# All pairwise products on one core: 16 KB pieces, and 9 of 16 steps made on VectorE from v v^T

## What was changed

A step covers 8 batches and the full 128 rows; a partition holds 16 consecutive rows i of one batch, so that a set of 8 batches is one 2 MB store with 16 KB pieces, in 8 slots of 2 MB. Of the 16 steps of a set, TensorE and ScalarE make 7 (one matmul of 128 rows each, evicted by ScalarE). VectorE makes 9 without a matmul: it takes the spread of x straight from PSUM, and multiplies it by x_i and by rows of v v^T that stand in SBUF ("gram"), in one instruction. These rows are made once in the head stage: GpSimd repeats v^T, TensorE makes five groups of products between head groups 3 to 6, and ScalarE evicts them. The first four passes have one set each.

```diff
-    SLOTS = 4
+    SLOTS = 8
...
-    TILE = 64
-    TILES = P // TILE
-    BLOCK = TILE // K
-    SET = BLOCK * TILES
+    SET = P // K
+    ROWS = B // SET
     SETS = 2
     PER_CHUNK = CHUNK // SET
-    PASSES = [((1, 0),), ((2, 0),)]
-    PASSES += [((1, g), (2, g)) for g in range(1, PER_CHUNK)]
-    PASSES += [((c, g), (c + 1, g)) for c in range(3, CHUNKS - 1, 2) for g in range(PER_CHUNK)]
-    PASSES += [((CHUNKS - 1, g), (CHUNKS - 1, g + 1)) for g in range(0, PER_CHUNK, 2)]
+    PASSES = [((1, g),) for g in range(PER_CHUNK)]
+    PASSES += [((c, g), (c + 1, g)) for c in range(2, CHUNKS, 2) for g in range(PER_CHUNK)]
     LAST = len(PASSES) - 1
-    RUN = 8
+    RUN = 16
     RUNS = F // RUN
-    STORES = SETS * TILES
-
-    UNITS = RUN // 2
-    PAIR = 2
+    GRAM_STEPS = 9
+    MADE_STEPS = RUN - GRAM_STEPS
+
     MID = 4
-    PLACES = UNITS * TILES + 1
     MADE = HEADS * FOUR
     MOVED = HALVED + HEADS * HEAD_EACH
+
+    GRAM_AT = ((3, 0), (4, 0), (4, 1), (5, 0), (6, 0))
+    GRAM_PAIR = 2
+    GRAM_BANKS = len(GRAM_AT)
+    GRAM_EACH = -(-GRAM_BANKS // FOUR)
...
+        x_rows = sb("x_rows", [ROWS, SET, F])
+        x_steps = sb("x_steps", [ROWS, RUN, RUNS, SET])
...
+        gram_sides = sb("gram_sides", [P, GRAM_EACH, GRAM_PAIR, RUNS, SET])
+        gram = sb("gram", [P, GRAM_STEPS, F])
+        fixed = sb("fixed", [P, MADE_STEPS, RUNS, SET])
+        scales = sb("scales", [P, RUN, ROWS])
         moving = [sb(f"moving{n}", [P, SETS, F]) for n in range(2)]
-        inter = sb("inter", [P, SLOTS, SETS, TILES, RUN * F])
+        inter = sb("inter", [P, SLOTS, RUN * F])
...
+        def gram_bank(n, e):
+            return head_bank(n + 1, 1 + e)
+
+        def gram_steps(j):
+
+            e = j % FOUR
+            return slice(e * PAD, (e + 1) * PAD), GRAM_PAIR * j, min(GRAM_PAIR * (j + 1), GRAM_STEPS)
...
+        AT = FIRST_STEPS + HEAD_STEPS * (HEADS - 2)
+        SPREADS = [bank[AT % BANKS], bank[(AT + 4) % BANKS]]
+        STEPS = [bank[(AT + n) % BANKS] for n in (-3, -2, -1, 1, 2, 3)]
...
             for k, sets in enumerate(PASSES):
-                for h in range(TILES):
-                    if h == 0:
-                        sp.wait_ge(dve_moved, dve_units(k, UNITS - 1))
-                    else:
-                        sp.wait_ge(act_moved, act_units(k, UNITS - 1))
-                    for s in range(len(sets)):
-                        b = four(k, s, h) * BLOCK
-                        sp.dma_start(inter_out[b:b + BLOCK, :].rearrange("b (q f) -> q b f", q=RUNS),
-                                     inter[:, slot_of(k), place_in_slot(k, s), h, :]).then_inc(stored[slot_of(k)], DMA)
+                sp.wait_ge(act_moved, act_steps(k, MADE_STEPS - 1))
+                for s in range(len(sets)):
+                    sp.wait_ge(dve_filled, set_number(k, s) + 1)
+                    b = eight(k, s) * SET
+                    sp.dma_start(inter_out[b:b + SET, :].rearrange("b (q f) -> q b f", q=RUNS),
+                                 inter[:, slot_of(k, s), :]).then_inc(stored[slot_of(k, s)], DMA)
...
+            pool.wait_ge(head_vT_ready, 1)
+            for j in range(GRAM_BANKS):
+                rows, t0, t1 = gram_steps(j)
+                if j >= FOUR:
+                    pool.wait_ge(gram_sides_ready, j - FOUR + 1)
+                pool.tensor_copy(gram_sides[rows, j // FOUR, 0:t1 - t0, :, :],
+                                 head_vT[rows, :].rearrange("p (q t a) -> p t q a", t=RUN, a=1)[:, t0:t1, :, :]
+                                 .to_broadcast([PAD, t1 - t0, RUNS, SET])).then_inc(gram_sides_ready, 1)
+            pool.wait_ge(gram_sides_ready, GRAM_BANKS)
...
             pool.tensor_copy(x_steps[:, :, :, :], x_rows[:, :, :].rearrange("p c (q t) -> p t q c", t=RUN)).then_inc(x_steps_ready, 1)
+            pool.wait_ge(x_steps_ready, 1)
             pool.wait_ge(vT_ready, 1)
+            pool.wait_ge(mask_ready, 1)
             pool.tensor_tensor(fixed[:, :, :, :],
-                               vT[:, :].rearrange("p (q t a) -> p t q a", t=RUN, a=1).to_broadcast([P, RUN, RUNS, BLOCK]),
+                               vT[:, :].rearrange("p (q t a) -> p t q a", t=RUN, a=1)[:, GRAM_STEPS:RUN, :, :]
+                               .to_broadcast([P, MADE_STEPS, RUNS, SET]),
                                block_mask[:, :].rearrange("p (a b c) -> p a b c", a=1, b=1)
-                               .to_broadcast([P, RUN, RUNS, BLOCK]),
+                               .to_broadcast([P, MADE_STEPS, RUNS, SET]),
                                ALU.mult).then_inc(fixed_ready, 1)
+            pool.wait_ge(fixed_ready, 1)
...
-            def make_step(k, u, n, h):
-
-                rows, sets = slice(h * TILE, (h + 1) * TILE), len(PASSES[k])
-                mm = pe.matmul(pair_at(k, place_of(u, h))[:, n, 0:sets, :].rearrange("p s f -> p (s f)"),
-                               fixed[rows, PAIR * u + n, :, :].rearrange("p q c -> p (q c)"),
-                               moving[k % 2][rows, 0:sets, :].rearrange("p s f -> p (s f)"), start=True, stop=True)
-                if n == PAIR - 1:
-                    mm.then_inc(made, 1)
+            def make_gram(n, e):
+                j = GRAM_AT.index((n, e))
+                rows, t0, t1 = gram_steps(j)
+                if j == 0:
+                    pe.wait_ge(gram_sides_ready, GRAM_BANKS)
+                if e == 0:
+                    pe.wait_ge(act_moved, act_count(n - 1, 2))
+                else:
+                    pe.wait_ge(dve_moved, dve_count(n - 1, 3))
+                for t in range(t1 - t0):
+                    mm = pe.matmul(gram_bank(n, e)[:, t, :],
+                                   gram_sides[rows, j // FOUR, t, :, :].rearrange("p q c -> p (q c)"), head_vT[rows, :],
+                                   start=True, stop=True)
+                mm.then_inc(gram_made, 1)
+
+            def make_step(k, a):
+                sets = len(PASSES[k])
+                pe.matmul(STEPS[(k * MADE_STEPS + a) % len(STEPS)][:, 0:sets, :].rearrange("p s f -> p (s f)"),
+                          fixed[:, a, :, :].rearrange("p q c -> p (q c)"),
+                          moving[k % 2][:, 0:sets, :].rearrange("p s f -> p (s f)"),
+                          start=True, stop=True).then_inc(made, 1)
+
+            def make_first_pass():
+
+                pe.wait_ge(fixed_ready, 1)
+                pe.wait_ge(sides_ready, 1)
+                pe.wait_ge(dve_moved, dve_count(HEADS - 2, 1))
+                make_step(0, 0)
+                pe.wait_ge(act_moved, act_count(HEADS - 2, 2))
+                make_step(0, 1)
+                pe.wait_ge(dve_moved, dve_count(HEADS - 2, 3))
+                make_step(0, 2)
+                pe.wait_ge(act_moved, act_count(HEADS - 1, 0))
+                make_step(0, 3)
+                pe.wait_ge(dve_moved, dve_count(HEADS - 1, 1))
+                make_step(0, 4)
+                pe.wait_ge(act_moved, act_count(HEADS - 1, 2))
+                make_step(0, 5)
+                pe.wait_ge(dve_moved, dve_count(HEADS - 1, 3))
+                spread_sets(1, SPREADS[1])
+                for a in range(len(STEPS), MADE_STEPS):
+                    pe.wait_ge(act_moved, act_steps(0, a - len(STEPS)))
+                    make_step(0, a)
 
             def make_pass(k):
-
-                if k > 0:
-                    pe.wait_ge(dve_moved, dve_units(k - 1, 2))
-                else:
-
-                    pe.wait_ge(act_moved, act_count(HEADS - 2, 2))
-                    pe.wait_ge(dve_moved, dve_count(HEADS - 2, 3))
-                    pe.wait_ge(fixed_ready, 1)
-                    pe.wait_ge(sides_ready, 1)
-                make_step(k, 0, 0, 0)
-                if k > 0:
-                    pe.wait_ge(act_moved, act_units(k - 1, 2))
-                make_step(k, 0, 0, 1)
-                make_step(k, 0, 1, 0)
-                make_step(k, 0, 1, 1)
-                if k > 0:
-                    pe.wait_ge(dve_moved, dve_units(k - 1, 3))
-                else:
-                    pe.wait_ge(act_moved, act_count(HEADS - 1, 2))
-                    pe.wait_ge(dve_moved, dve_count(HEADS - 1, 3))
-                make_step(k, 1, 0, 0)
-                if k > 0:
-                    pe.wait_ge(act_moved, act_units(k - 1, 3))
-                make_step(k, 1, 0, 1)
-                make_step(k, 1, 1, 0)
-                make_step(k, 1, 1, 1)
-                pe.wait_ge(dve_moved, dve_units(k, 0))
-                if k < LAST:
-                    spread_sets(k + 1, pair_at(k, MID)[:, 0, :, :])
-                pe.wait_ge(act_moved, act_units(k, 0))
-                make_step(k, 2, 0, 0)
-                pe.wait_ge(dve_moved, dve_units(k, 1))
-                make_step(k, 2, 0, 1)
-                make_step(k, 2, 1, 0)
-                make_step(k, 2, 1, 1)
-                pe.wait_ge(act_moved, act_units(k, 1))
-                make_step(k, 3, 0, 0)
-
-                if k < LAST:
```

(145 more changed lines are left out.)

49 lines of the change are left out of this document (22 added, 27 removed).

## The program it belongs to

```python
# x: 512 x 256, w: 256, v: 256 x 16, all float32
linear = w * x
vv = v @ v.T
inter = jnp.einsum('bi,bj,ij->bij', x, x, vv)
return jnp.concatenate([linear, inter.reshape(B, -1)], axis=1)
```

## The kernel as it stood

| | |
|---|---|
| time, median of 3 (lowest to highest) | 336.84 us (336.12 to 337.55) |
| the profiled execution's own time, and its span | 336.65 us, 334.9 us |
| busy: TensorE, VectorE, ScalarE, GpSimd | 283.9, 182.6, 198.7, 11.4 us |
| DMA packets, bytes, mean rate | 23,472, 136.35 MB, 407 GB/s |
| written to HBM over the span | 134.74 MB, 406 GB/s |
| chain that ended last, by engine | PE 42%, DMA 40% |

### Profiler output for the unedited kernel

The page is one execution under the profiler, slowest core; times in us unless marked ns, Lnnn a source line. Parts: engine busy times, 40 slices in busy tenths (PEclk is TensorE's granted clock), DMA queues, the critical chain, the costliest instruction groups (busy, mean ns, idle before and its releaser), DMA issues.

```text
span 334.9 us, 3432 instructions
## 1 busy us (share of the span) xinstructions
PE 283.9 (85%) x1224; PEld 165.8 (50%) x1224; DVE 182.6 (55%) x186; ACT 198.7 (59%) x501; POOL 11.4 (3%) x22
## 2 busy tenths in 40 slices
PE   8999999999999999988789899899898989970000
PEld 6767655555555555544455255455454546630000
DVE  5875666666666666655545556645564645650000
ACT  3666777777777777755655567755575755751000
POOL 6510000000000000000000000000000000000000
PEclk9999999999999999999999699989799897997555
DMA  6999999999999999999999999999999999999997
GB/s 162 388 387 389 406 392 420 417 420 420 422 419 420 417 417 424 421 421 418 417 420 424 421 417 422 419 421 417 420 421 423 419 417 422 423 422 421 418 422 307
DMA packets 23472, 136.35 MB, mean 407 GB/s; under 512 B 2528, under 2 KB 3872, under 8 KB 8096
## 3 DMA queue, kind: packets, MB, share of 16 engines
q1 hardware_dynamic: 23136, 135.88, 99.0%
q10 hardware_dynamic: 320, 0.26, 0.3%
HBM read 1.39 MB, written 134.74 MB: 406 GB/s over the span
## 4 chain that ended last, share of the span: by engine, by line
PE 42%; DMA 40%; SPq 3%; ACT 3%; DVE 2%; issue 0%; ACTq 0%
DMA out_dram<-inter 40%; PE banks L404 31%; PE banks L354 4%; SPq L261 3%; PE banks L396 3%; ACT inter L538 3%; DVE inter L614 1%; PE banks L329 1%; PE banks L458 1%; DVE inter L588 0%; PE banks L358 0%; PE banks L490 0%; PE banks L346 0%; PE banks L336 0%; PE banks L465 0%
## 5 line engine op out<-in xcount | busy, mean ns | idle before, releaser
L538 ACT ACTIVATE inter<-banks,scales 128x256 f32<-128x256 f32 x480 | 187.3, 477 | 93.6 <-PE banks L404 62.4
L404 PE MATMUL banks<-moving,fixed 64*128 64x512 f32 (+1 forms) x992 | 233.8, 607 | 2.3 <-ACT inter L538 2.0
L614 DVE TENSOR_TENSOR inter<-banks,scales 128x1024 f32<-128x1024 f32 x116 | 141.0, 1224 | 106.0 <-PE banks L404 73.0
L404 PEld LDWEIGHTS banks<-moving,fixed 64*128 64x128 f32 x992 | 141.5, 193 | 92.1 <-issue 53.5
L354 PE MATMUL banks<-x_sets,pick 32*128 32x512 f32 x54 | 30.7, 648 | 12.3 <-DVE inter L614 12.3
L354 PEld LDWEIGHTS banks<-x_sets,pick 32*128 32x128 f32 x54 | 7.9, 182 | 32.9 <-DVE inter L614 32.5
L562 DVE TENSOR_TENSOR moving<-banks,vT 128x512 f32<-128x512 f32 (+1 forms) x31 | 20.9, 674 | 3.8 <-PE banks L354 1.4
L513 ACT ACTIVATE inter<-banks 128x512 f32<-128x512 f32 x14 | 7.6, 595 | 5.1 <-PE banks L396 5.1
L588 DVE COPY inter<-banks 128x512 f32<-128x512 f32 x14 | 9.0, 684 | 3.0 <-PE banks L396 2.9
L396 PE MATMUL banks<-sides 32*128 32x256 f32 x112 | 9.9, 400 | 0.0
L396 PEld LDWEIGHTS banks<-sides 32*128 32x128 f32 x112 | 7.4, 191 | 1.6 <-issue 0.7
(11 more groups left out here) (40 smaller groups left out, 21.3 us busy)
## 6 DMA issues: line engine op xcount, KB each, us to landing
out_dram<-inter SPq DMA_DIRECT2D x126, 1024.0 KB, 25.0
out_dram<-inter SPq DMA_DIRECT2D x4, 256.0 KB, 3.6
out_dram<-inter SPq DMA_DIRECT2D x2, 512.0 KB, 4.0
x_rows<-in_r_x_dram SPq DMA_DIRECT2D x1, 512.0 KB, 5.1
out_dram<-linear SPq DMA_DIRECT2D x1, 512.0 KB, 10.8
x_sets<-in_r_x_dram SPq DMA_DIRECT2D x1, 480.0 KB, 6.8
w_rows<-in_L_rec_w_dram ACTq DMA_DIRECT2D x1, 128.0 KB, 5.2
x_pair<-in_r_x_dram ACTq DMA_DIRECT2D x1, 64.0 KB, 2.6
```

The source lines that it names most:

```text
L404: mm = pe.matmul(pair_at(k, place_of(u, h))[:, n, 0:sets, :].rearrange("p s f -> p (s f)"), fixed[rows, PAIR * u + n, :, :].rearrange("p q ...
L538: move = act.activation(inter[:, slot_of(k), place_in_slot(k, s), 1, t * F:(t + 1) * F], pair_at(k, place_of(u, 1))[:, n, s, :], ACT.Copy, ...
L614: dve.tensor_tensor(inter[:, slot_of(k), :, 0, t * F:(t + PAIR) * F] .rearrange("p s (t f) -> p t s f", t=PAIR), pair_at(k, place_of(u, 0) ...
```

## Expected

The prediction took store traffic to bound the kernel, with the 16 DMA engines always busy. Larger pieces save 3.5 us and the start costs 0.7: 336.8 - 3.5 + 0.7 = 334.0 us, range 331.0 to 338.0.

## Measured

The edit cost 2.9% of the run time.

| | before | after |
|---|---|---|
| time, median (lowest to highest) | 336.87 us (336.12 to 337.55) | 350.39 us (344.46 to 351.86) |
| the profiled execution's own time, and its span | 336.65, 334.9 us | 351.86, 350.0 us |
| ratio of times, 95% interval | | 1.0293 (1.0173 to 1.0414) |

The change makes the kernel slower. Executions of the changed kernel differ by over 2%; the ratio is of the two shortest, 344.46 and 348.99 us, and so lies under the ratio of the medians.

What follows compares the result with a forecast made beforehand.

Steps and rivals of the forecast that it cites:

- the rate of 16 KB pieces: Set stores: a 16 KB piece takes about 615 ns, 426 GB/s, 1.3% more, so 3 to 4 us go.
- the engines fit beside the stores: Per two sets, 9.9 us of stores: VectorE 8.4 us, ScalarE 6.7, TensorE about 5 to 7; all fit.
- The way to a slower time: VectorE's fused three-operand step takes 0.60 us, two sets 11.5 us, VectorE paces the kernel, about 380 us; slower had 0.16.
- the term for the start: Longer head stage, first set's store at 29 to 31 us: 0 to 2 us may be lost, 0.7 us counted.
- a piece's time is a constant: Set stores: about 9 ns fixed and 37 ns per KB, so about 615 ns for a 16 KB piece.

## Review

### Why the prediction was wrong

It was 334.0 us in a range of 331 to 338, with faster the likeliest, and 350.39 us came out. The main cause is the start: with the work for the v v^T rows left out of the head stage (ones in their place) the kernel took 341.67 us, so that work costs 8.7 us of the 13.5 lost (5.1 of 9.9, if the mean of the two shortest executions of the changed kernel, 346.7 us, is taken). The second is that the 16 KB pieces start at about half rate. With ones for v v^T and the sets stored to a scratch tensor in HBM, the kernel took 341.60 us where the destination was written as 16 groups of 8 rows, the shape that it has in the output, and 336.75 us where the same pieces were written as one list of 128 rows. That is 4.9 us, and takes back what the higher rate later gives.

**Right: the rate of 16 KB pieces.** From 384 GB/s with 2 KB and 420 GB/s with 8 KB the prediction worked out 426 GB/s for 16 KB, and 426 was measured from 100 us on. (Its 615 ns for a piece comes from 9.8 ns and 37.8 ns per KB, which it rounded down to 9 and 37.) Over some 290 us of stores this is worth 4.1 us (290 x (1 - 420/426)), about the 3 to 4 that were counted. It didn't come out in any time, though: even with the list of 128 rows, which has no slow start, the kernel took 336.75 us against 336.87 before, as its DMA engines ended far apart: from 326 to 334 us they worked 0.62, 0.16, 0.06 and 0.04 of their time, two us each.

**Right: the engines fit beside the stores.** VectorE's fused step was put at 0.42 us and took 0.40 (216.3 us for 540). The way to a slower time that the prediction named, a VectorE step of 0.60 us that paces the kernel, did not come.

**Wrong: the term for the start, 0.7 us.** The prediction saw that the v v^T work lengthens the head stage, put the first set's store at 29 to 31 us, and counted 0.7 us for it. At the full clock this was nearly right: when only the pieces were changed, to 8 KB, an execution whose TensorE clock stayed at 1.00 in the head issued that store at 31.3 us and took 338.79 us, as long as the kernel with 8 KB pieces and no v v^T work (338.77 us, the median). The work made the head 4.1 us longer there (the store of the linear part, which follows the last head store, at 27.14 us in place of 23.01), but the head's stores lasted until the first set's came. In the changed kernel's profiled execution the first set's store was issued at 39.4 us, when the stores of the head had long run out: 228 GB/s moved from 20 to 45 us where 384 to 390 moved before.

What the term left out is TensorE's clock. In that trace it went from 1.00 to 0.50 (2.4 to 1.2 GHz) at about 15 us and stayed there to 35 us, and the same head took another 6.4 us (linear store at 33.50 us against 27.14). TensorE had little to spare in the head stage: before, it was busy 9.99 of the 10 us from 10 to 20 us and 9.64 of the next 10, and the change adds five more groups of products, with their waits for ScalarE. Just before the fall, from 10 to 15 us, it was busy 4.65 us in the changed kernel's trace and as much in the execution whose clock did not fall, so why it fell in the one is open. The Trainium skill (TensorE: Matmul & The Clock Gate, Part 1: The HAM clock gate) says that how busy TensorE has been sets its clock, and that the phase differs from run to run. The traces agree on the second, 0.50 in one execution and 1.00 in the other with the same head; on the first they show no difference, 4.65 us of 5 in both.

So a fall of the clock is a risk, not a certainty, and not the only way for the head to be late: with three more matmuls on zeros in each of six head groups the clock was at 1.00 from 13 us on, and the linear store still came at 34.8 us (347.70 us in all). Whether the clock fell in the changed kernel's other three executions, 344.46 to 351.80 us, is not shown: their head stage was not traced, and their mean clock was 0.905 to 0.910 against 0.892 in the profiled one. That the v v^T work in the head costs the time (8.7 us by the medians) is shown; how that divides into work and clock rests on one execution of each kernel.

**Wrong: that a piece's time is a constant.** The sum took 0.615 us for every 16 KB piece from the first one on. With all 16 engines busy, they took about 1.04 us at first (share 0.95 at 239 GB/s with the v v^T work left out) and came down to 0.61 only after some 30 us, in each run with 16 KB pieces to a destination of 16 groups of 8. With the destination written as 128 rows, from the same partitions to addresses within 0.5 KB, they took 0.61 from 35 us on. So it is how a store's destination is written that makes it slow at first; that this works by the way in which the store is dealt out to the engines is argued. The mean at first is 1.7 times the later one, and this goes away with time, which fits engines that share something in pairs while they are in step and then drift apart. Which partitions an engine takes the trace doesn't show, so the shared thing is argued, not shown.

The Trainium skill names a candidate: by DMA: Bandwidth & Descriptors, Why a DMA increments its semaphore by 16 and not by 1, the slowest dimension of the access patterns sets how many engines a DMA is split over, and by SBUF — State Buffer, Door 1: The DMA port swizzle, partitions 32 apart lie on one port. With 16 groups of 8, if engine n takes partitions 8n to 8n + 7, engines 0 to 3 would begin on the same ports as engines 4 to 7, and 8 to 11 on those of 12 to 15. For one transfer to 128 partitions, the Trainium skill (DMA: Bandwidth & Descriptors, The descriptor swizzle) gives each engine one port of its own; if a store as a list of 128 rows is split alike, no two engines share one. The two shapes of the scratch tensor agree with that, 279 against 437 GB/s from 40 to 45 us.

The kernel before does not fit so easily: its sets too have a destination of two dimensions, 32 groups of 4 batches, and if each engine takes two neighbouring groups, these are the same partitions 8n to 8n + 7; yet it moved 402 and 419 GB/s from 30 to 40 us, with 8 KB pieces. What else it takes for a slow start stays open.

**What is left.** With the v v^T work left out and 8 KB pieces, the kernel took 338.77 us, 1.9 us over before. So the parts of the 13.5 us between the medians are 8.7 (the head's work and clock), 2.9 (16 KB in place of 8 KB pieces, the slow start less the gain: 341.67 - 338.77) and 1.9 for all else, the first set's and the linear part's stores among it, which were not tried one by one. The end has a share in these parts: the DMA engines worked 0.73 and 0.12 of the changed kernel's last 10 us, and would have ended some 5.7 us sooner in step, against some 2.3 us before, where they worked 0.54 of the last 5 us (estimates from these shares). The new split of the steps between TensorE and VectorE cost nothing that shows after 80 us: with 8 KB pieces the stores then move at 420 GB/s, as before.

### What to carry to other kernels

A kernel whose stores set the time lives on the lead that it has over them. Before work is put into the stage that builds the lead, count what that stage's slowest chain has to spare there, at the lower clock too, and not what the engines have to spare on average: here the first set's store at 31.3 us came in time for the queue, and at 39.4 us it didn't. And take the rate of a larger piece from stretches whose destination has the same shape: 16 groups of 8 rows started near half the rate of a plain list of 128 rows.

### What was not expected of the hardware

With every DMA engine busy, the rate of the same 2 MB stores from the same partitions was 249 GB/s (35 to 40 us) with a destination of 16 x 8 rows and 426 GB/s with one of 128, at addresses within 0.5 KB. The slow phase needs no empty queue (share 0.95 and more with the v v^T work left out), and it lasted about 30 us with 16 KB pieces and about 8 us with 8 KB pieces. TensorE's clock was 0.50 for 20 us of the head stage in one execution, and 1.00 all through the same head instructions in an execution of the kernel that differs only in its 8 KB stores; TensorE was busy 4.65 us of the 5 us before, in both.
